# Attention value product by key tiles, spread parameter loads, and two probability scalings in four on ScalarE

### What does this kernel compute?

```python
for i in range(L):                                   # L = 4
    q, k, val = split(h @ W_qkv[i])                  # 16 heads of 64
    kr = (r @ W_r[i])
    AC = einsum('bqhd,bkhd->bhqk', q + u, k)
    BD = einsum('bqhd,khd->bhqk', q + v, kr)
    prob = softmax((AC + BD) * inv_sqrt_d)
    vec = einsum('bhqk,bkhd->bqhd', prob, val)
    h = layer_norm(h + vec @ W_o[i], ln1_g[i], ln1_b[i])
    ff = relu(h @ W_ff1[i] + b_ff1[i]) @ W_ff2[i] + b_ff2[i]
    h = layer_norm(ff, ln2_g[i], ln2_b[i])
```

### Which lines change?

Before, half 0 of the value product made queries 0 to 255 over all four key tiles and half 1 queries 256 to 511, with a semaphore for the transfers of each half. Now half 0 multiplies key tiles 0 and 1 for all 512 queries and half 1 adds key tiles 2 and 3. Both need all 16 transfers of the pair, and there is one semaphore for them. ScalarE scales the steps with q = 1 and q = 2 (before: q = 2 alone). The load of the feed-forward and normalisation parameters is cut in two and issued behind pairs 0 and 1 of the layer's second item, not as one block before it. SyncE's inner loop over batch rows is written out. The splitting of the next layer's weights moves from step 9 to step 4 of an item and its store from pair 3 to pair 2. Some of the work before the loop is in another order.

```diff
-    MOVED = 16 * KT * KT // 2
+    MOVED = 16 * KT * KT
...
-    SPLIT_AT, LOW_H_AT = 9, 26
+    SPLIT_AT, LOW_H_AT = 4, 26
...
-        mv_in = [[sem(f"mv{i}{half}_in") for half in "ab"] for i in range(2)]
+        mv_in = [sem(f"mv{i}_in") for i in range(2)]
...
         def on_act_probs(n):
 
-            return n % KT == 2
+            return n % KT in (1, 2)
...
-            def load_o(l):
+            def load_ff(l):
                 sp.dma_start(WF1[:, :], wf1_d[l]).then_inc(ld_o, 16)
                 sp.dma_start(WF2[:, :, :], wf2_d[l].rearrange("(a p) d -> p a d", p=P)).then_inc(ld_o, 16)
                 sp.dma_start(BF1[:, :], bf1_d[l]).then_inc(ld_o, 16)
+
+            def load_ln(l):
                 for n, row in enumerate((ln1g_d, ln1b_d, ln2g_d, ln2b_d)):
                     sp.dma_start(LN[:, n, :], row[l].partition_broadcast(P)).then_inc(ld_o, 16)
                 sp.dma_start(LN[:, 4, :], bf2_d[l].partition_broadcast(P)).then_inc(ld_o, 16)
...
-            load_wo(0)
-            load_o(0)
...
+                    load_wo(0)
+                    sp.wait_ge(c_out, 32)
+                    sp.wait_ge(zero_ok, 2)
+                    for p in range(2):
+                        load_terms(0, p)
...
-            sp.wait_ge(c_out, 32)
-            sp.wait_ge(zero_ok, 2)
-            for p in range(2):
-                load_terms(0, p)
+            load_ff(0)
+            load_ln(0)
...
-                                     ).then_inc(mv_in[p % 2][i // 2], 16)
+                                     ).then_inc(mv_in[p % 2], 16)
...
-                    if p == 3:
+                    if p == 2:
                         store_parts(next_l, it, b)
...
-            def next_o(l, it):
-                wait_alone(sp, h2_ok, it + 2)
-                load_o(l)
+            def next_ln(l, it):
+                wait_alone(sp, h2_ok, it + 1)
+                load_ln(l)
 
             with sp.Fori(0, L) as l:
-                it = sp.snap(l * B)
                 nl = sp.snap((l + 1) & (L - 1))
-                load_item(l, it, 0, l, nl, {2: lambda: next_wo(l, it)})
-                next_o(l, it)
-                with sp.Fori(1, B - 1) as b:
-                    load_item(l, sp.snap(l * B + b), b, l, nl)
-                it = sp.snap(l * B + (B - 1))
-                load_item(l, it, B - 1, nl, nl, after={1: lambda: next_w(nl, it, 0), 4: lambda: next_w(nl, it, 1)})
+                for b in range(B):
+                    it = sp.snap(l * B + b)
+                    if b == 0:
+                        load_item(l, it, b, l, nl, {2: lambda: next_wo(l, it)})
+                    elif b == 1:
+                        load_item(l, it, b, l, nl, after={0: lambda: next_ln(l, it), 1: lambda: load_ff(l)})
+                    elif b < B - 1:
+                        load_item(l, it, b, l, nl)
+                    else:
+                        load_item(l, it, b, nl, nl, after={1: lambda: next_w(nl, it, 0), 4: lambda: next_w(nl, it, 1)})
                 next_w(nl, it, 2)
...
-            pool.wait_ge(norm_ok, 1)
-            pool.wait_ge(ld_raw0, 32)
-            nc.gpsimd.tensor_copy(WQK[:, 0], RAW0).then_inc(wh_ok, 1)
-            low_h(hh_ok, 1)
             sum_k(0, 0, 0, FIRST, [1, 1])
             high_k(0, 0)
             low_k(0, 0)
             low_q(0, FIRST, [1, 1])
+            pool.wait_ge(ld_raw0, 32)
+            nc.gpsimd.tensor_copy(WQK[:, 0], RAW0).then_inc(wh_ok, 1)
+            low_h(hh_ok, 1)
...
                 if q == 0:
-                    for half in range(2):
-                        wait_alone(dve, mv_in[p % 2][half], moves + (p // 2 + 1) * MOVED)
+                    wait_alone(dve, mv_in[p % 2], moves + (p // 2 + 1) * MOVED)
...
             def values(p, half, pairs, moves):
 
-                wait_alone(pe, mv_in[p % 2][half], moves + ((p + 2) // 2 + 1) * MOVED)
                 if half == 0:
+                    wait_alone(pe, mv_in[p % 2], moves + ((p + 2) // 2 + 1) * MOVED)
                     wait_alone(pe, vec_in, pairs + (p + 3))
-                for a in range(KT):
+                for a in range(2 * half, 2 * half + 2):
                     for h in range(2):
                         r = slice(h * DH, (h + 1) * DH)
-                        ins = mm(PVB[r, half * 256:half * 256 + 256], VV[:, p % 4, a, r],
-                                 PT[:, p % 2, 2 * half:2 * half + 2, h, a, :], start=(a == 0), stop=(a == KT - 1))
+                        ins = mm(PVB[r, :], VV[:, p % 4, a, r], PT[:, p % 2, :, h, a, :], start=(a == 0), stop=(a == KT - 1))
                 if half:
                     ins.then_inc(pv_ok, 1)
```

More of the change, by code:

```diff
@@ L615, in _ @@
                     nc.scalar.copy(HTS[:, 0, :], HTC[:, :]).then_inc(hh_ok, 1)
-                if key == ("v", 0):
-                    act.wait_ge(wl_ok, 1)
                 if key == ("q", 0):
@@ L802, in _ @@
             v.tensor_copy(HTC[:, :], PVB[:, :]).then_inc(htc_ok, 1)
+            signed_gate(link)
             dve.wait_ge(wh_ok, 1)
             v.tensor_tensor(WQK[:, 1], RAW0, WQK[:, 0].bitcast(F32), ALU.subtract).then_inc(wl_ok, 1)
-            signed_gate(link)
             dve.wait_ge(wl_ok, 1)
@@ L809, in _ @@
             dve.wait_ge(zero_ok, 2)
-            for signal, n in ((exp_ok, 4), (mv_in[0][0], MOVED), (mv_in[0][1], MOVED), (act_ok, 1), (pv_ok, 1), (o_in, 1)):
+            for signal, n in ((exp_ok, 4), (mv_in[0], MOVED), (act_ok, 1), (pv_ok, 1), (o_in, 1)):
                 dve.sem_inc(signal, n)
@@ L879, in _ @@
                 moves = dve.snap(it * (PAIRS // 2 * MOVED))
-                acts = dve.snap(it * PAIRS)
-                scales = dve.snap(it * (STEPS - PAIRS))
+                acts = dve.snap(it * (2 * PAIRS))
+                scales = dve.snap(it * (STEPS - 2 * PAIRS))
                 fills = dve.snap(fills_before(it))
@@ L898, in _ @@
             for n in range(STEPS - 2, STEPS):
-                turn(n, (ITEMS - 1) * (STEPS - PAIRS), (ITEMS - 1) * PAIRS, (ITEMS - 1) * (PAIRS // 2 * MOVED))
+                turn(n, (ITEMS - 1) * (STEPS - 2 * PAIRS), (ITEMS - 1) * 2 * PAIRS, (ITEMS - 1) * (PAIRS // 2 * MOVED))
             def add_branch(b):
```

### Where does the old version spend its time?

One profiled execution on the slowest core, in us unless ns is written; L12 is line 12 of the kernel. 1 busy time (PEld: TensorE's weight loads), 2 busy tenths in 40 slices (PEclk: granted clock), 3 DMA queues, 4 the chain that ended last, 5 costly groups with the idle time before them and its releaser, 6 DMA issues.

```text
span 2285.7 us, 48018 instructions
## 1 busy us (share of the span) xinstructions
PE 2039.1 (89%) x13462; PEld 1329.1 (58%) x13462; DVE 1688.6 (74%) x2743; ACT 1482.0 (65%) x3392; POOL 1291.2 (56%) x1471
## 2 busy tenths in 40 slices
PE   7998998998989998989898999898999895499888
PEld 2655665665656565656565666565666563266666
DVE  6877786776777877767777787677787773677776
ACT  4676776675767776767676777676777672256554
POOL 6666676665666766666666676666676662100000
PEclk9999999999999999999999999999999997799999
DMA  8677776777777777877776778776777687000000
GB/s 298 167 175 185 179 191 169 177 192 190 182 186 183 183 174 181 200 181 192 188 180 161 187 182 204 183 191 173 183 184 184 162 212 223 1 1 5 5 5 5
DMA packets 168379, 365.77 MB, mean 160 GB/s; under 512 B 39768, under 2 KB 74840, under 8 KB 166880
## 3 DMA queue, kind: packets, MB, share of 16 engines
q1 hardware_dynamic: 168160, 363.14, 63.4%
HBM read 70.17 MB, written 18.09 MB: 39 GB/s over the span
## 4 chain that ended last, share of the span: by engine, by line
PE 50%; SPq 18%; DVE 12%; issue 12%; ACT 4%; DMA 2%; POOL 1%; DVEq 1%; POOLq 0%; ACTq 0%
SPq L343 15%; PE SB L1105 13%; PE PVB L1118 9%; PE PJ L1224 6%; PE SB L1215 4%; DVE MIN L853 3%; PE PJ L1073 3%; PE PJ L1065 3%; PE PJ L1051 3%; PE OAC L1127 2%; PE PJ L1045 2%; DVE TR L870 2%; ACT PR L642 2%; ACT PR L654 2%; DMA PT<-TR 2%
## 5 line engine op out<-in xcount | busy, mean ns | idle before, releaser
L642 ACT ACTIVATE PR<-SB,MIN 128x512 f32<-128x512 f32 x1024 | 697.0, 691 | 430.6 <-DVE MIN L853 430.0
L853 DVE TENSOR_REDUCE MIN<-SB 128x2 f32<-128x1024 f32 x512 | 622.5, 1216 | 404.7 <-PE SB L1105 404.1
L478 POOL TENSOR_SCALAR PR<-PR,RC 128x512 f32<-128x512 f32 x770 | 523.8, 693 | 525.0 <-DVE RC L858 525.0
L870 DVE STREAM_TRANSPOSE TR<-PR 128x1024 f32<-128x1024 f32 x514 | 629.4, 1225 | 39.3 <-DMA PT<-TR 30.4
L1118 PE MATMUL PVB<-PT,VV 128*64 128x256 f32 x4160 | 511.2, 388 | 19.0 <-DMA PT<-TR 19.0
L1118 PEld LDWEIGHTS PVB<-PT,VV 128*64 128x64 f32 x4160 | 279.8, 137 | 219.4 <-issue 105.4
L1105 PE MATMUL SB<-KH,QH 64*128 64x512 f32 x1024 | 260.7, 505 | 125.8 <-issue 86.5
L1105 PEld LDWEIGHTS SB<-KH,QH 64*128 64x128 f32 x1024 | 97.3, 186 | 324.5 <-issue 197.5
L642 ACT ACTIVATION_READ_ACCUMULATOR PR<-SB,MIN 128x1 f32 x1024 | 211.3, 206 | 0.0
L1105 PE MATMUL SB<-KL,QH 64*128 64x512 f32 x1024 | 206.6, 398 | 0.0
L1105 PE MATMUL SB<-KH,QL 64*128 64x512 f32 x1024 | 206.4, 398 | 0.0
(11 more groups left out here) (135 smaller groups left out, 2892.8 us busy)
## 6 DMA issues: line engine op xcount, KB each, us to landing
PT<-TR SPq DMA_DIRECT2D x2064, 128.0 KB, 2.4
KR<-keys_of_positions SPq DMA_DIRECT2D x131, 256.0 KB, 2.8
keys_of_positions<-PT SPq DMA_DIRECT2D x8, 1024.0 KB, 6.5
weight_parts<-F SPq DMA_DIRECT2D x32, 256.0 KB, 2.9
F<-in SPq DMA_DIRECT2D x16, 256.0 KB, 3.7
Y<-H SPq DMA_DIRECT2D x16, 256.0 KB, 3.1
WQK<-weight_parts SPq DMA_DIRECT2D x8, 512.0 KB, 5.4
WQK<-weight_parts SPq DMA_DIRECT2D x8, 384.0 KB, 4.3
```

Source lines behind the costliest of these rows:

```text
L478: last = nc.gpsimd.tensor_scalar(pr, pr, RC[:, n % 4, h:h + 1], 1.0, ALU.mult, ALU.mult)
L642: nc.scalar.activation(PR[:, n % 4, h, :], SB[n % 2][:, h * 512:h * 512 + 512], ACT.Exp, bias=MIN[:, n % 4, h:h + 1], scale=-1.0, accum_ou ...
L853: v.tensor_reduce(MIN[:, n % 4, :], SB[n % 2][:, :].rearrange("p (h s) -> p h s", h=2), AX_X, ALU.min).then_inc(min_ok, 1)
L870: v.transpose(TR[:, p % 2, :, :, q, :].rearrange("p j a r -> p a j r"), PR[:, n % 4, :, :].rearrange("p h (k j r) -> p (h k) j r", k=KT, r ...
```

### How long did it take before?

| what | value |
|---|---|
| median time of 3 runs | 2285.44 us (2276.82 to 2292.28) |
| profiled execution: its time | 2287.51 us |
| its span | 2285.7 us |
| PE (TensorE matmul) busy | 2039.1 us, 89% |
| PEld (weight loads, beside the matmuls) busy | 1329.1 us, 58% |
| DVE (VectorE) busy | 1688.6 us, 74% |
| ACT (ScalarE) busy | 1482.0 us, 65% |
| POOL (GpSimd) busy | 1291.2 us, 56% |
| chain that ended last | PE 50%, SP queue 18%, DVE 12%, issue 12%, ACT 4%, DMA 2%, POOL 1% |
| mean granted TensorE clock | 0.959 |

### Faster or slower?

Run time went up by 3.4%.

The kernel after the change takes 2366.36 us in the median of 4 runs (2362.82 to 2366.79), the kernel before beside it 2288.86 us. The ratio is 1.0341, 95% interval 1.0293 to 1.0388: slower by 3.4%.

A forecast was written before the change was run, and what follows sets the result against it. It took three limits to alternate in the loop: the sixteen transfers of a pair, VectorE's finish of the previous item, and TensorE's unnamed border wait. Sum: 2285 - 14 - 3 + 5 = 2273 us, range 2245 to 2300.

The forecast's parts named there:

- the value product: TensorE's loop: fewer, longer matmul records save 0.08 us a half over 256 halves, 21 us, of which 14 us counts.
- the parameter loads: Queue of transfers: the longer parameter loads' delay is split; with the prologue's order, a gain of 3 us.
- the wait for the transfers: First half of the value product needs all sixteen moves; most lateness hides, costing 0.3 us an item, 5 us in all.
- zero for GpSimd: GpSimd loses as much scaling work as ScalarE takes; nothing in the chain waits for it for long, so zero.
- strongest way to slower: Transfers hold TensorE at the first half in three pairs an item, 38 us, about 2306 us; slower by over 1%: 0.16.
- More scaling on ScalarE: ScalarE takes 256 more scalings, 183 us, 1.4 us a pair, staying under TensorE's 11.9 us; counted as zero.

### Why was the prediction wrong?

It forecast 2273 us, a small gain, with a range of 2245 to 2300; measured were 2366.36 us against 2288.86 us, 3.4% slower. The direction was wrong.

**The main cause was in no term of its sum.** The sum had the value product, the parameter loads and the wait for the transfers, and it counted zero for GpSimd because "nothing in the chain waits for it for long". Moving the split of the next layer's weights, which GpSimd does, from step 9 to step 4 of an item was left out without a reason. The measured slowdown comes from this move: GpSimd reaches the split before its raw weights are there and waits for them in each of 16 items, 121.6 us in all. What GpSimd does behind the split comes late: TensorE waits 101.2 us for QL (a part of the next pair's queries) and VectorE 140.8 us for scaled probabilities. With the split and its store alone put back, the kernel took 2254.85 us, 111.5 us less; with split and store alone moved in the kernel before, 2458.91 us, 168 us more; with both left early but the load of the raw weights issued ahead of the sixteen transfers before it, 2259.05 us. All the rest of the change together is a gain of about 1.6%.

It could have been read from the trace of the kernel before. There the load of the raw weights (F) stands behind a set of sixteen transfers, those of the last pair of the item before, and is issued at 883.36 us; the page gives a median of 3.7 us to landing, so F is there at about 887.1 us. First the queue that issues transfers, then GpSimd, in the timeline of the kernel before (L478 scales probabilities, L458 makes KS, a part of the next pair's keys, and L502 is the split):

```profile
883.36 0.39 SPq L349 DMA_DIRECT2D F<-in  x1
```

```profile
879.17 1.36 POOL L478 TENSOR_SCALAR PR<-PR,RC 128x512 f32<-128x512 f32 x2 [3.40 <-DVE RC L858]
880.50 1.27 POOL L458 TENSOR_TENSOR KS<-KS,KR 128x512 f32<-128x512 f32 x1
...
895.64 0.61 POOL L502 CAST F<-F 128x512 fp32r<-128x512 f32 x1
```

The scaling at 879.17 us is the one of step 4, so an early split would stand from 880.5 to 887.1 us, 6.6 us. The kernel after shows 6.38 us in one item and 121.6 / 16 = 7.6 us in the mean. At its old place, 895.64 us, the split had 8.5 us to spare.

**A faster value product.** The prediction took 0.08 us off each half of a pair's product, 14 us in all, for fewer and longer matmul records. The mechanism was wrong: sixteen records of 256 elements take 1.88 us in the chain of waits and eight of 512 take 1.87 us. The product does bring a gain, for another reason. With it alone the kernel before took 2263.37 us, 27 us less (1.2%), and TensorE no longer stands idle at the item's border: the scores' idle time at "issue" went from 86.5 to 16.5 us, and q8, a queue that brings instructions, from 101 packets to 10. The likely reason is that TensorE had waited there for its own instructions; the two numbers fell together, but no row ties them. The prediction saw 4.73 us of that wait and said that the trace names nothing for it; the 101 packets on the page were the hint. That the gain forecast here did come is luck. The Trainium skill, in "Runtime: NRT & Kernel Launch", section "Instruction fetch mechanics", says that TensorE's instruction memory holds 2048 instructions and that a taken branch forces a fetch when its target lies outside the two pages then held. The change drops 4160 - 2080 = 2080 matmuls and as many weight loads over the run, about 256 instructions an item. The runs agree with the Trainium skill in kind, that the jump back to a loop's start can cost a fetch; neither 2048 nor the two pages were probed.

**The first half needs all sixteen transfers.** The prediction gave this 5 us and named, as its strongest way to slower, 38 us of waits and 2306 us. The wait is real: 69.2 us in the kernel after and 95.1 us in the one with the split put back, against 19.0 us before. But the latter is 1.6% faster than the kernel before, so this rival does not explain the slowdown. What it does is to give back most of the border's time: in the run with the product alone 70.0 us of idle time left the scores and 66.2 us came before the value product. These two nearly cancel. What else made the 27 us was not run apart; one thing that went with the border's wait is the low clock behind it, 0.50 for 4.9 us in an item of the kernel before, where the run with the product alone has the border's scores at full speed. The queue that issues the transfers, at some 12.7 us for a pair, became the next limit; its share of the chain is 25% to 27% in the faster kernels, 18% before.

**More scaling on ScalarE, and the spread loads.** The prediction gave them nothing and 3 us. ScalarE's scaling grew by 339.7 - 169.9 = 169.8 us (183 us were expected) and VectorE waits 21.1 us for it in the kernel after, 7.4 us before. With the product alone the ratio is 0.9878 (0.9850 to 0.9907), with all parts but the early split 0.9843 (0.9814 to 0.9872). That is 8.5 us (0.4%) between the two, clear of the spread of their runs (2261.34 to 2268.28 us against 2253.09 to 2256.68 us), so scaling, spread loads, the written-out loop and the prologue's order together are a small gain. They were not run apart.

### What carries over to other kernels?

When a step that consumes a transfer is moved forward in an engine's order, put two times side by side before anything else: when the engine would reach it, and when the transfer in front of it, with all that is queued ahead on the issuing engine, has landed. An engine that works in order pays such a wait with everything behind it, so a side job that nobody waits for can stop the main path; move its load forward first. And a gain at one place (here TensorE's wait at the item's border) is only worth what the next limit, here the queue of transfers, leaves of it.

### What did the runs show of the hardware that was not expected?

TensorE's wait at the loop's end went away when its loop got shorter. Two lengths were seen, and nothing between them: 13462 matmul records in the run go with 101 packets of instructions on q8 and waits of the scores for "issue" of up to 7.8 us, 11382 records with 10 packets and a longest such wait of 1.6 us.

A pause of TensorE costs more than itself. After 6.75 us without work the granted clock was 0.50 (1.2 GHz) for at least the next 5.4 us, and the eight score matmuls that take 1.13 us at full clock took 2.07 us.

In the value product a matmul of 512 elements takes twice the time of one of 256 on the same 128x64 weights. A record has a median of 592 ns against 379 ns, but eight of them take 1.87 us and sixteen of the others 1.88 us, so the duration of a record tells little of its cost.
